# A transformer sandwich on eight cores: the same tasks in another global order, with other PSUM banks

### What does this kernel compute?

```
def reference(x, ...):
    x = x + layernorm(attention(layernorm(x)))      # causal, 16 heads of 8, 4 key/value groups, rope
    x = x + layernorm(local_layers(layernorm(x)))   # 2 layers, below
    return x

def layer(x):                                       # of the 2 local layers
    h = shift_token(x)
    q, k, v = split(h @ wqkv)                       # 8 heads of 64
    q, k = l2norm(q) * q_scale, l2norm(k) * k_scale
    q, k = rotary_xpos(q, k)                        # products with cos and sin tables, by position
    x = x + windowed_attention(q, k, v) @ wo        # windows of 64, each sees itself and the one before
    h = layernorm(shift_token(x)) * ln_g + ln_b
    a, g = split(h @ w1 + b1)
    return x + (a * gelu(g)) @ w2 + b2
```

### What was edited?

Only the string `ORDER` changes: the tasks are the same, their order and most bank letters differ, over the whole list. At the head, `tables:0:0:0` (VectorE, waits for tabs and scales of layer 0) was the second task and is now far down in the causal part; `split_high:0:0:0` (ScalarE, waits for w_raw of layer 0) moves behind the first row maxima; both `causal_blank` tasks now stand ahead of `masks`; `ffn_shift:0:1:0` and `ffn_gain:0:1:0` (layer 1) and `split_high:0:1:0` move from the local part into the causal part, and `tables:0:1:0` moves to a later place in the local part.

```diff
--- before.py
+++ after.py
 ORDER = """
-causal_x_turn:0:0:0:s0 tables:0:0:0 causal_copy_x:0:0:0 causal_variance:0:0:0 causal_x_turn:0:0:1:s1 causal_variance:0:0:1
-causal_center:0:0:0:s2 causal_copy_w:0:0:0 split_high:0:0:0 causal_blank:0:0:0 causal_seed:0:0:0 causal_rstd:0:0:0
-causal_project:0:0:0:s3 causal_project:1:0:0:s0 causal_seed:0:0:1 causal_rstd:0:0:1 causal_copy_x:0:0:1 causal_add_bias:1:0:0
-causal_add_bias:0:0:0 masks:0:0:0 causal_rope_cos:0:0:0 causal_rope_sin:0:0:0 causal_rope_add:0:0:0 causal_pack:0:0:0
-causal_project:1:0:1:s2 causal_project:0:0:1:s1 causal_k_turn:0:0:0:s0 causal_rope_sin:1:0:0 causal_rope_cos:1:0:0
-causal_rope_add:1:0:0 causal_pack:1:0:0 causal_blank:0:0:1 causal_copy_v:0:0:0 causal_q_turn:0:0:0:s3 causal_copy_k:0:0:0
...
+causal_x_turn:0:0:0:s0 causal_x_turn:0:0:1:s1 causal_center:0:0:0:s2 causal_copy_x:0:0:0 causal_copy_x:0:0:1 causal_copy_w:0:0:0
+causal_variance:0:0:0 causal_variance:0:0:1 causal_project:0:0:1:s3 causal_project:1:0:0:s0 causal_seed:0:0:1
+causal_project:0:0:0:s1 causal_blank:0:0:1 causal_blank:0:0:0 causal_seed:0:0:0 causal_rstd:0:0:0 causal_rstd:0:0:1
+causal_add_bias:1:0:0 masks:0:0:0 causal_add_bias:0:0:0 causal_rope_sin:0:0:0 causal_rope_cos:0:0:0 causal_project:1:0:1:s2
+causal_rope_add:0:0:0 causal_pack:0:0:0 causal_rope_cos:1:0:0 causal_rope_sin:1:0:0 causal_rope_add:1:0:0 causal_pack:1:0:0
+causal_k_turn:0:0:0:s0 causal_copy_k:0:0:0 causal_add_bias:0:0:1 causal_add_bias:1:0:1 causal_q_turn:0:0:0:s1 causal_copy_q:0:0:0
...
+causal_row_max:8:0:0 causal_row_max:7:0:0 split_high:0:0:0 causal_copy_q:2:0:0 causal_copy_q:1:0:0 causal_copy_q:3:0:0
+causal_scores:2:0:0:pa causal_row_max:2:0:0 causal_rope_sin:0:0:1 causal_scores:1:0:0:pb causal_row_max:1:0:0
+causal_scores:0:0:0:pa causal_scores:3:0:0:pb causal_row_max:0:0:0 causal_row_max:3:0:0 ffn_shift:0:1:0:s1 causal_scores:11:0:0:pa
...
+causal_copy_v:0:0:0 causal_scores:12:0:0:pa ffn_gain:0:1:0 causal_copy_max:0:0:0 causal_row_max:10:0:0 causal_row_max:12:0:0
...
+causal_copy_q:2:0:1 causal_select:14:0:0 tables:0:0:0 causal_row_max:9:0:1 split_high:0:1:0 causal_values:6:0:0
...
```

More of the change, by code:

```diff
@@ L156 @@
-causal_exp:23:0:1 causal_select:22:0:1 h:1:0:0 causal_copy_o:1:0:1 causal_exp:24:0:1 causal_scores_t:27:0:1:s2
-causal_scores_t:25:0:1:s3 causal_scores_t:20:0:1:s0 causal_row_max:19:0:1 project_qk:1:0:0:pb tables:0:1:0 square:0:0:0 low:1:0:0
-causal_exp:29:0:1 causal_select:24:0:1 causal_select:23:0:1 causal_select:21:0:1 causal_exp:20:0:1 causal_exp:25:0:1
-causal_scores_t:28:0:1:s1 causal_exp:27:0:1 square_sums:0:0:0 causal_max_turn:3:0:1:s0 rope:0:0:0 causal_exp:28:0:1
-causal_copy_max:3:0:1 square:1:0:0 causal_select:29:0:1 causal_scores_t:26:0:1:s3 square_sums:1:0:0 causal_select:20:0:1
@@ L166 @@
-square_sums:2:0:0 causal_values:11:0:1 causal_scores_t:35:0:1:s3 square:3:0:0 rope:2:0:0 causal_select:38:0:1 causal_select:31:0:1
-causal_select:39:0:1 causal_copy_o:2:0:1 square_sums:3:0:0 causal_scores_t:37:0:1:s0 causal_exp:37:0:1 causal_exp:35:0:1
-causal_scores_t:34:0:1:s2 causal_scores_t:36:0:1:s0 causal_exp:36:0:1 rope_add:2:0:0 causal_o_turn:1:0:1:s3 causal_select:37:0:1
-limit:0:0:0 causal_values:12:0:1:s0 causal_exp:34:0:1 causal_select:36:0:1 seed:0:0:0 causal_select:34:0:1 causal_o_turn:2:0:1:s2
@@ L170 @@
-causal_values:14:0:1 rope:3:0:0 newton:0:0:0 causal_divide:1:0:1 causal_divide:2:0:1 causal_divide:0:0:1 causal_select:35:0:1
-causal_values:13:0:1 causal_values:15:0:1 causal_copy_o:3:0:1 rope_add:3:0:0 causal_o_turn:3:0:1:s0 causal_divide:3:0:1
-ffn_shift:0:1:0:s3 scale:2:0:0 causal_attn_turn:0:0:1:s2 causal_copy_attn:0:0:1 turn_k:2:0:0:s1 causal_out_project:0:0:1:s0
-scale:1:0:0 ffn_gain:0:1:0 causal_out_bias:0:0:1 causal_variance:1:0:1 scale:0:0:0 copy_k:2:0:0 turn_q:1:0:0:s3 turn_q:2:0:0:s2
@@ L178 @@
-row_max:0:0:0 causal_copy_u:0:0:1 h:0:0:1 exp:0:0:0 low:0:0:1 invert:1:0:0 exp:1:0:0 split_low:0:1:0 ffn_gain:0:0:0
-project_qk:0:0:1:pa square:0:0:1 causal_copy_u:1:0:1 invert:0:0:0 square_sums:0:0:1 project_qk:1:0:1:pb h:1:0:1 low:1:0:1
-weigh:1:0:0 weigh:3:0:0 weigh:2:0:0 weigh:0:0:0 copy_v:0:0:0 rope:0:0:1 rope_add:0:0:1 project_v:2:0:0:s0 copy_v:2:0:0
-copy_v:3:0:0 project_v:1:0:0:s3 square:1:0:1 project_v:0:0:1:s2 copy_v:0:0:1 project_v:3:0:1:s0 ffn_center:1:0:0:s1 ffn_copy:1:0:0
-copy_v:1:0:0 project_qk:2:0:1:pa square_sums:1:0:1 square:2:0:1 rope:1:0:1 square_sums:2:0:1 project_v:1:0:1:s2
@@ L183 @@
-project_qk:3:0:1:pb p_turn:0:0:0:s1 copy_v:3:0:1 square:3:0:1 copy_p:0:0:0 copy_v:1:0:1 shift_v:0:0:0 p_turn:1:0:0:s3
-p_turn:3:0:0:s0 ffn_center:0:0:0:s1 copy_p:1:0:0 rope:2:0:1 square_sums:3:0:1 rope_add:1:0:1 limit:0:0:1 rope:3:0:1 rope_add:2:0:1
-rope_add:3:0:1 seed:0:0:1 newton:0:0:1 ffn_copy:0:0:0 scores:2:0:0:pa project_v:2:0:1:s2 p_turn:2:0:0:s3 copy_p:2:0:0 copy_v:2:0:1
-pass_p:3:0:0 values:0:0:0:s1 copy_o:0:0:0 scale:2:0:1 scale:0:0:1 out:0:0:0:s3 scale:3:0:1 scores:3:0:0:pb values:1:0:0:s2
@@ L196 @@
-p_turn:5:0:1:s1 copy_p:4:0:1 copy_o:0:0:1 values:1:0:1:s3 copy_p:5:0:1 copy_o:1:0:1 rstd:0:0:0 row_max:3:0:1 rstd_turn:0:0:0:s0
-exp:6:0:1 values:2:0:1:s2 copy_o:2:0:1 normalise:0:0:0 out:0:0:1:s1 gate:0:0:0:s3 out:1:0:1 gate:1:0:0:s0 out:2:0:1
-hidden:0:0:0:s2 exp:7:0:1 invert:3:0:1 gelu:0:0:0 weigh:7:0:1 product:0:0:0 gelu:1:0:0 weigh:6:0:1 p_turn:7:0:1:s3 p_turn:6:0:1:s0
-pass_p:7:0:1 copy_p:6:0:1 down:0:0:0:s2 values:3:0:1:s3 gate:2:0:0:s0 copy_o:3:0:1 out:3:0:1 residual:0:0:1 hidden:1:0:0:s3
@@ L200 @@
-gelu:2:0:0 product:1:0:0 hidden:2:0:0:s0 stat_turn:0:0:1:s1 product:2:0:0 down:1:0:0 variance:0:0:1 down:2:0:0 result:0:0:0
-rstd_seed:0:0:1 ffn_center:0:1:0:s3 rstd:0:0:1 rstd_turn:0:0:1:s0 h:0:1:0 low:0:1:0 result:1:0:0 ffn_copy:0:1:0 h:1:1:0
-project_qk:0:1:0:pa project_qk:1:1:0:pb square:0:1:0 normalise:0:0:1 low:1:1:0 gate:1:0:1:s1 square_sums:0:1:0 gate:0:0:1:s3
-rope:0:1:0 gelu:1:0:1 square:1:1:0 square_sums:1:1:0 rope:1:1:0 rope_add:0:1:0 hidden:2:0:1:s2 gate:2:0:1:s0 gelu:2:0:1 gelu:0:0:1
@@ L204 @@
-hidden:0:0:1:s1 project_qk:2:1:0:pa hidden:1:0:1:s0 project_qk:3:1:0:pb rope_add:1:1:0 square:2:1:0 product:2:0:1
-square_sums:2:1:0 ffn_center:1:1:0:s3 project_v:3:1:0:s2 product:1:0:1 product:0:0:1 down:0:0:1:s0 project_v:2:1:0:s1 square:3:1:0
-square_sums:3:1:0 rope:2:1:0 limit:0:1:0 down:1:0:1 down:2:0:1 copy_v:3:1:0 project_v:0:1:0:s2 seed:0:1:0 result:0:0:1
-result:1:0:1 copy_v:0:1:0 h:0:1:1 rope_add:2:1:0 low:0:1:1 newton:0:1:0 rope:3:1:0 project_qk:0:1:1:pa square:0:1:1 scale:2:1:0
-project_v:0:1:1:s2 scale:1:1:0 project_v:1:1:0:s0 h:1:1:1 copy_v:2:1:0 ffn_copy:1:1:0 square_sums:0:1:1 low:1:1:1
@@ L213 @@
-rope_add:2:1:1 turn_q:1:1:0:s0 rope:3:1:1 project_v:2:1:1:s3 turn_q:3:1:0:s1 copy_q:1:1:0 copy_q:3:1:0 scores:0:1:0:pa limit:0:1:1
-copy_v:2:1:1 shift_v:0:1:0 seed:0:1:1 scores:1:1:0:pb copy_v:1:1:1 shift_v:0:1:1 row_max:0:1:0 newton:0:1:1 rope_add:3:1:1
-row_max:1:1:0 scale:2:1:1 exp:0:1:0 exp:1:1:0 invert:0:1:0 scores:2:1:0:pa weigh:0:1:0 turn_k:2:1:1:s0 exp:2:1:0 weigh:1:1:0
-p_turn:0:1:0:s1 exp:3:1:0 p_turn:1:1:0:s3 scores:3:1:0:pb scale:3:1:1 copy_p:0:1:0 copy_p:1:1:0 row_max:2:1:0 turn_k:3:1:1:s2
@@ new lines @@
+causal_scores_t:9:0:0:s3 causal_scores:16:0:0:pb causal_exp:9:0:0 causal_exp:5:0:0 causal_select:4:0:0 causal_select:5:0:0
+causal_select:7:0:0 causal_max_turn:1:0:0:s2 causal_values:0:0:0:s0 causal_copy_max:1:0:0 causal_scores:17:0:0:pa
+causal_select:9:0:0 causal_row_max:16:0:0 causal_row_max:17:0:0 causal_k_turn:0:0:1:s3 causal_rope_add:1:0:1
+causal_scores_t:13:0:0:s1 causal_copy_k:0:0:1 causal_scores:14:0:0:pb causal_values:1:0:0 causal_values:2:0:0
+causal_scores_t:18:0:0:s2 causal_values:3:0:0 causal_scores:5:0:0:pa causal_exp:13:0:0 causal_pack:1:0:1 causal_row_max:14:0:0
@@ new lines @@
+causal_q_turn:3:0:1:s3 causal_exp:18:0:0 causal_copy_q:3:0:1 causal_scores_t:12:0:0:s1 causal_exp:12:0:0 causal_copy_o:0:0:0
+causal_scores_t:10:0:0:s2 causal_scores:15:0:0:pb causal_scores_t:11:0:0:s3 causal_exp:11:0:0 causal_row_max:5:0:0
+causal_exp:10:0:0 causal_scores_t:16:0:0:s1 causal_scores:19:0:0:pa causal_scores_t:19:0:0:s0 causal_q_turn:0:0:1:s3
+causal_copy_q:0:0:1 causal_select:12:0:0 causal_row_max:15:0:0 causal_exp:16:0:0 causal_scores_t:15:0:0:s2 causal_scores:20:0:0:pb
+causal_select:11:0:0 causal_select:13:0:0 causal_scores_t:17:0:0:s3 causal_select:10:0:0 causal_exp:19:0:0 causal_select:19:0:0
@@ new lines @@
+causal_select:23:0:0 causal_exp:29:0:0 causal_row_max:6:0:1 causal_o_turn:0:0:0:s2 causal_scores:3:0:1:pb causal_row_max:1:0:1
+causal_exp:25:0:0 causal_scores:18:0:0:pa causal_select:20:0:0 causal_scores_t:28:0:0:s3 causal_row_max:18:0:0
+causal_values:8:0:0:s0 causal_select:25:0:0 causal_select:24:0:0 causal_select:29:0:0 causal_max_turn:3:0:0:s1
+causal_copy_max:3:0:0 causal_scores:0:0:1:pa causal_exp:28:0:0 causal_select:26:0:0 causal_copy_v:0:0:1 causal_select:27:0:0
+causal_row_max:3:0:1 causal_values:9:0:0 causal_select:28:0:0 causal_scores_t:31:0:0:s1 causal_values:10:0:0 causal_divide:0:0:0
@@ new lines @@
```

(91 more changed lines are left out.)

145 lines of the change are left out of this document (36 added, 109 removed).

### What did one profiled run look like?

The page is one execution under the profiler, slowest core; times in us unless marked ns, Lnnn a source line. Parts: engine busy times, 40 slices in busy tenths (PEclk is TensorE's granted clock), DMA queues, the critical chain, the costliest instruction groups (busy, mean ns, idle before and its releaser), DMA issues.

```text
span 348.8 us, 6611 instructions; the slowest of 8 cores (341.0 to 348.8 us)
## 1 busy us (share of the span) xinstructions
PE 281.9 (81%) x2427; PEld 191.7 (55%) x2438; DVE 237.5 (68%) x498; ACT 204.6 (59%) x552; POOL 156.9 (45%) x255
## 2 busy tenths in 40 slices
PE   3303689999999999787997799989968589999990
PEld 2202466557666565476665577536556366675660
DVE  5029799867469999867799057268989932355646
ACT  2011316766575898158754998746545799985530
POOL 8203105373443669850756744202489796531000
PEclk9956699999999999879699999999989999999997
DMA  4791000000000000000040400000004210000002
GB/s 85 233 307 51 0 2 1 1 2 2 0 2 0 3 1 2 0 0 3 0 107 3 105 5 2 0 0 2 0 0 105 58 53 2 2 3 2 0 2 60
DMA packets 4831, 10.50 MB, mean 30 GB/s; under 512 B 448, under 2 KB 3264, under 8 KB 4544
## 3 DMA queue, kind: packets, MB, share of 16 engines
q1 hardware_dynamic: 4800, 10.08, 10.7%
HBM read 5.88 MB, written 0.52 MB: 18 GB/s over the span
## 4 chain that ended last, share of the span: by engine, by line
PE 46%; DVE 20%; ACT 11%; POOL 8%; issue 6%; DVEq 0%; ACTq 0%; POOLq 0%
PE psum L1128 5%; PE psum L1150 4%; ACT local_own L765 4%; PE psum L1305 4%; PE psum L1163 4%; PE psum L1080 4%; PE psum L1278 4%; PE psum L1287 3%; PE psum L1256 2%; POOL local_own L634 2%; DVE local_own L966 2%; POOL local_own L625 2%; PE psum L1266 2%; PE psum L1208 2%; PE psum L1131 2%
## 5 line engine op out<-in xcount | busy, mean ns | idle before, releaser
L887 DVE TENSOR_REDUCE causal_own<-psum 128x2 f32<-128x768 f32 (+3 forms) x44 | 48.3, 1124 | 15.9 <-PE psum L1131 15.7
L625 POOL TENSOR_TENSOR local_own<-local_own,crossed_qk 128x1024 f32<-128x1024 f32 x16 | 38.0, 2376 | 33.5 <-DVE crossed_qk L968 33.5
L698 ACT ACTIVATE causal_own<-psum 128x512 f32<-128x512 f32 x80 | 44.1, 608 | 14.4 <-PE psum L1150 13.6
L639 POOL TENSOR_TENSOR local_own<-local_own,rden 128x512 f32<-128x512 f32 x32 | 32.7, 1045 | 43.4 <-DVE rden L992 43.3
L765 ACT ACTIVATE local_own<-psum,neg_max 128x128 f32<-128x128 f32 x128 | 46.4, 426 | 7.7 <-DVE neg_max L980 7.7
L576 POOL TENSOR_TENSOR idle<-idle 128x1 f32<-128x1 f32 x80 | 18.1, 226 | 50.9 <-ACT causal_own L698 50.8
L765 ACT ACTIVATION_READ_ACCUMULATOR local_own<-psum,neg_max 128x1 f32 x128 | 33.5, 265 | 0.0
L1150 PE MATMUL psum<-causal_qmT,causal_kT 128*128 128x384 f32 (+3 forms) x128 | 31.8, 350 | 0.8 <-ACT causal_own L698 0.8
L634 POOL TENSOR_TENSOR local_own<-local_own,rs 128x1024 f32<-128x1024 f32 x16 | 30.5, 1931 | 2.8 <-DVE rs L340 2.8
L1128 PE MATMUL psum<-causal_kT,causal_qT 128*128 128x512 f32 (+3 forms) x128 | 30.9, 350 | 1.0 <-DVE causal_own L887 0.9
L1208 PE MATMUL psum<-w_high,h_high 128*128 128x512 f32 x48 | 23.9, 498 | 7.0 <-DVE h_low L947 4.2
(11 more groups left out here) (144 smaller groups left out, 596.2 us busy)
## 6 DMA issues: line engine op xcount, KB each, us to landing
...
tabs<-tab SPq DMA_DIRECT2D x2, 512.0 KB, 13.2
...
cos<-cos SPq DMA_DIRECT2D x1, 320.0 KB, 8.0
```

What stands on the lines that cost most here:

```text
L625: pool.tensor_tensor(qk[b][:, i], qk[b][:, i], crossed_of(i, l, b), ALU.add).then_inc(roped, 1)
L639: pool.tensor_tensor(probs[b][:, h % 4], probs[b][:, h % 4], rden[b][:, h, :].rearrange("p (i a) -> p i a", a=1).to_broadcast([P, TT, P]), ...
L698: act.activation(probs_c[b][:, f % SLOTS], bank, ACT.Exp, scale=SCALE1).then_inc(read, 1)
L887: dve.tensor_reduce(qpack[b][:, i, js[0]:js[-1] + 1, two, NEG_MAX].rearrange("p j g -> p g j"), bank[:, :, 0:len(js) * w].rearrange("p g ( ...
```

### How long did it take before?

| what | before |
|---|---|
| median of 3 runs (lowest, highest) | 350.65 us (350.09, 351.78) |
| profiled execution: its own time | 350.63 us |
| its span, slowest core (core 6) | 348.8 us |
| spans of the 8 cores | 341.0 to 348.8 us |
| PE busy | 281.9 us, 81% |
| DVE busy | 237.5 us, 68% |
| ACT busy | 204.6 us, 59% |
| POOL busy | 156.9 us, 45% |
| DMA | 10.50 MB, mean 30 GB/s |

### Faster or slower?

New time over old: 0.9399, so faster.

The kernel after took 329.92 us (median), against 350.88 us before in the same comparison: 21.0 us less, ratio 0.9399 with a 95% interval of 0.9369 to 0.9429. The profiled execution took 329.63 us, with a span of 327.8 us on its slowest core, core 1; the spans of the eight cores run from 324.0 to 327.8 us, against 341.0 to 348.8 us before.

A forecast was written before the change was run, and what follows sets the result against it. VectorE's wait for the layer-0 tables bounds the start, TensorE the causal part after it. Sine 18.4 us sooner, about 1 us more from cast and blanks, 1 us charged, no clock gain: 332 us, range 323 to 342.

The forecast's parts named there:

- VectorE's wait bounds the start and passes to the end: Kernel start: layer-0 tables hold VectorE's queue 17.85 us, until 24.00; TensorE limits afterwards, so time saved comes off the end.
- the split's move: Weight splits, with the tables (about 2 us), now lie inside the busy causal part; 1 us charged for both.
- the rope's sine near 13 us: At the start: sine begins near 13 instead of 31.57 us, 18.4 us less, with sin landing at 13.2 or a little earlier.
- the prediction's count of its work: VectorE from 24.00 to the sine: 7.57 us of work, 2 us of it tables; sine could begin at about 11.7.
- 1 us for a cast and a memset: First 128x128 cast took 1.57 us beside a GpSimd blanking memset; both blanks made early save about 1 us more.
- 1 us for tables and split inside the busy part: Causal part: tables, about 2 us, and weight splits now lie there on engines with slack; 1 us charged.
- no gain for the clock: Clock, 0.67 on average in 20 to 50 us, will be low for a while again; no gain taken.
- the rest of the list at nothing: The 300 us behind the start: reshuffled too, but no gain or loss was entered in the sum for them.
- the strongest danger: Behind the start: poorer banks and queues, TensorE held by row maxima or layer-1 product; could cost 20 us, ending at 352.

### Why was the prediction right, and where its sum was off?

The main cause of the 21.0 us is two waits at the heads of two in-order queues. VectorE's second task, the product of layer-0 tables and scales, held it for 17.85 us for a transfer that only the local part needs. Behind it, ScalarE's split of the first weights would have held the start for some 8 us by itself. With the tables alone put back into the new order the time went from 329.9 to 346.3 us; with the tables alone moved late in the old order it fell from 350.9 to 343.1; with the weight split moved late as well, to 335.0 us. That is 15.9 of the 21.0 us from two tasks of the list. The other 5 us come from the order and banks of the tasks behind the head: some 3 with the causal part (331.9 us with the first 529 tasks new and the rest old) and some 2 with the local part behind it. A part of the 5 is no gain of the new order but what the two moved tasks cost in the old one, where the causal stage grew from 102.4 to 104.4 us (mean of eight cores) when they came into it. Whether order or banks bring the rest was not taken apart.

The Trainium skill, "PSUM — Partial Sum Buffer", section "Engine vs sequencer instructions", states that the queues of ScalarE, VectorE and GpSimd are strict FIFO. The traces agree: nothing ran on VectorE in the 17.85 us up to 24.00, although the x of both sequences had landed by 7.01 us, when TensorE began to transpose the second.

Point by point:

- The prediction said that VectorE's wait bounds the start and passes to the end because TensorE is the limit behind it. The passing is right: between two cores of the kernel before, 7.59 us of later landing were 7.60 us at the first score product and 7.6 us of span. The bound was only half seen. ScalarE's split waited for its weights too and began at 18.43 us, with the seeds of the first rstd behind it, so with VectorE's wait alone taken away the kernel still took 343.1 us. The prediction counted the split's move as a cost and never as a gain; its sum came out because the change moves both tasks, and that was luck.
- It put the rope's sine near 13 us, 18.4 us sooner, by the landing of sin. The sine started at 15.20 us on the slowest core and at 13.63 at best, so the term measured 16.4 us. The chain that held it there began with the x of the second sequence, which TensorE waited for until 8.33 us: its transposition, its copy and the copy of the weights on ScalarE, and a projection from 10.59 us on, so that the bias addition began at 13.60 us. VectorE stood idle in between 0.53 us for that x, 1.31 for the seeds and 0.62 for the projection, and the prediction's count of its work holds no such waits. It is no matter of the new order: with the two tasks moved in the old one, the sine started at 15.43 us on the slowest core.
- It took 1 us for a cast and a memset that had run side by side. The cast did fall from 1.57 to 0.23 us, and the way from the sine to the first score product from 8.99 to 7.75 us. In a run of its own this can't be seen: with the first 37 tasks new, three runs took 333.2 to 336.8 us, against 334.4 to 335.9 in the four with the two tasks moved alone.
- It charged 1 us for tables and split inside the busy part. In the old order the causal stage took 104.4 us with both in it and 102.4 without (means of eight cores), so there the charge was too small; in the new order it took 99.0 us with the tables in it and 98.4 with them put back at the head. The tables themselves took 3.2 us among other work and 2.0 at the head.
- It took no gain for the clock. That holds: the first score product of 2 x 384 columns took 0.98 us in both traces and the same product 0.59 us at 27.61 us in the new one, so both stages begin at the lower of the two levels, and the granted clock over the causal stage was 0.99 in both on core 6. What vanished is mostly the low clock over time in which TensorE had nothing to do.
- It put the rest of the list at nothing, and named as the strongest danger that it could be 20 us worse, with the layer-1 product waiting for its weights. This step failed, in the good direction, and the product ran at 33.25 us with no wait before it. On the slowest cores the sum reads: the start gave 17.6 us (first score product at 40.56 and 22.95), where 19.4 were forecast (18.4 at the sine and 1 for the cast); the causal stage gave 2.6 us (102.1 and 99.6), where 1 was to be paid; what follows gave 0.8 us (206.1 and 205.3), where nothing was put. 3.6 and 0.8 us too little, against 1.8 too much, are the 2.6 us between the forecast gain of 18.4 us and the 21.0 measured. So 332 us came this near partly because two errors went against each other.
